# Moving the store of a K batch behind the loads of its turn in the first stage of an attention and feed-forward kernel

## The chip, the cores and the metric

The kernel runs on one core of a Trainium2 chip. The metric is the device time of one execution, in microseconds (us); lower is better.

## The reference, cut to what matters

A block of cross attention with rounded operands, followed by a feed-forward block. 1600 tokens of width 512 attend to 5776 context rows with 16 heads of width 32:

```python
q = (layernorm(x) @ Wq + bq) * scale      # 1600 x 512
k, v = split(cond @ Wkv + bkv)            # 5776 x 512 each
q, k = fq_sym(q, axis=-1), fq_sym(k, axis=-1)   # to 127 steps, per token and head
v = fq_sym(v, axis=keys)
attn = fq_unsigned(softmax(q @ k.T))
x = x + (attn @ v) @ Wp + bp
x = x + ffn(layernorm(x))                 # 512 -> 2 * 1408 -> 512, with rounding of its inputs
```

## The kernel before, in words

The program has an instruction stream for each engine; each runs its own stream in order, and waits on semaphores. Nearly every transfer is issued by SyncE (SP), in the order that its stream is written out. A wait in that stream holds back all that stands behind it.

The first stage makes two things at once. The 13 token tiles (turn t = 0 to 12, NT = 13) become Q rows: layernorm on VectorE, transposes and the product with Wq on TensorE, rounding on VectorE into QS, and a store of QS to a scratch tensor in HBM (line 405). The 46 context units of 128 keys (NU = 46) become K and V of head group 0, four units to a batch (NBT = 12 batches). SP loads unit k into CT, a ring of four buffers, once TensorE is done with unit k - 4 (line 302, semaphore s_ku). TensorE makes K and V of a unit in one of two PSUM banks, PK and PO in turn, so it starts unit k only when ScalarE has evicted unit k - 2 (line 534, s_kve; evictions on lines 711 and 713).

A K batch b goes through VectorE (the scale), GpSimd (`k_scale`), ScalarE (`k_round`), GpSimd (`k_parts`) and ScalarE (`k_high`). The last two write the three parts of K into KS, and SP stores KS to k_rows in HBM (`store_k`, line 318). There is one KS buffer. So `k_high(b)` (line 730) and the last step of `k_parts(b)` (line 1108) wait until the store of batch b - 1 has landed (s_kd).

The orders in which the engines go through a turn t:

- TensorE: Q product of tile t (line 569), transposes of tile t+1 (line 560), units 4t+4 to 4t+7.
- ScalarE: `x_sqrt(t+2)` (line 742), the copy of the transposes of tile t+1 into XNT (line 748), evictions of units 4t+4 to 4t+7, `k_high(t-1)`, `k_round(t)`.
- VectorE: layernorm of tile t+2 (which waits for `x_sqrt(t+2)`), the scales of batch t, rounding of Q tile t into QS (line 936).
- GpSimd: `k_scale(t)`, `k_parts(t-1)`.
- SP: `store_k(t-2)`, the load of token tile t+3, the loads of units up to 4t+9, a wait for QS of tile t, its store.

In turn 12 SP also loads the weights of head group 1 (`load_wg(1)`), the first four units of group 1, and issues three of the four transposing loads of head 0's K (`load_head(0, 1..3)`, line 374), the third of which needs nine stored batches. After the loop come the stores of the last batches, the fourth piece of head 0's K (which needs all of them landed), its Q (line 365), the transposing copies of V (line 427), and then the unit loads of the first attention steps (line 431). The attention has 200 steps (NA) in which TensorE, between the four chunks of scores of a step, also works on the units of later groups; it waits for those unit loads in its stream. The feed-forward block follows.

The queue of the first stage is written out by hand:

```python
for b in range(NT - 2, NBT):
    store_k(0, b)
load_head(0, NC_)
```

Of the kernel before, what the change touches and what calls it, by code (L numbers as in the profile page):

```python
# [44 lines left out]
NT = -(-TOK // P)  # L45
# [28 lines left out]
NBT = len(BATCH)  # L74
# [58 lines left out]
def build(nc, x, ctxt, ctxl, Wq, bq, Wkv, bkv, Wp, bp, w13T, w2T, norm_w, eye, Qd, Kd, Vd, Od, out):  # L133
    ctx = ExitStack()
    with ctx:
# [161 lines left out]
        def _(sp):  # L297
            def load_unit(g, u):
                k = g * NU + u
                n = unit_rows(u)  # L300
                if k >= RING:
                    sp.wait_ge(M["s_ku"], k - RING + 1)
                sp.dma_start(CT[k % RING][:, :, 0:n], ctxl if u == NU - 1 else ctxt[u]).then_inc(s_ct[k % RING], 16)
# [8 lines left out]
            def store_k(g, b):  # L312

                kb, us = g * NBT + b, BATCH[b]
                full = len(us) - (us[-1] == NU - 1)
                sp.wait_ge(M["s_kp"], kb + 1)
                sp.wait_ge(M["s_kh"], kb + 1)
                sp.dma_start(Kd[g, us[0] * P:(us[0] + full) * P].rearrange("(n p) h c -> p n (h c)", p=P),
                             KS[:, 0:full].rearrange("p n h c -> p n (h c)")).then_inc(M["s_kd"], 16)
                if full < len(us):  # L320
                    sp.dma_start(Kd[g, KEYS - ULAST:KEYS], KS[0:ULAST, full]).then_inc(M["s_kl"], 16)

            def load_wg(g):
                if g:
                    sp.wait_ge(M["s_ku"], g * NU)
                sp.dma_start(bk_b[:, g % 2, :], bkv[g * GC:(g + 1) * GC].partition_broadcast(P)).then_inc(M[f"s_bk{g % 2}"], 16)
                sp.dma_start(WG[:, :, 0, :], wkv_v[:, :, g * GC:(g + 1) * GC]).then_inc(M["s_wg"], 16)
                sp.dma_start(WG[:, :, 1, :], wkv_v[:, :, C + g * GC:C + (g + 1) * GC]).then_inc(M["s_wg1"], 16)
# [19 lines left out]
            def load_x(t):  # L348
                s = M[f"s_x{t % 2}"]
                if t >= 2:  # L350
                    sp.wait_ge(M["s_xn"], t - 1)
                if t < FULL:
                    sp.dma_start(XT[t % 2], x_v[t * P:(t + 1) * P, :]).then_inc(s, 16)
                else:
                    for part in range(2):
                        sp.dma_start(XT[t % 2][part * LAST:(part + 1) * LAST, :],
                                     x_v[t * P:TOK, :]).then_inc(s, 16)

            def load_head(h, piece):

                if piece == 0:
                    if h >= 3:

                        sp.wait_ge(M["s_qk"], NC_ * PAIRT * ((h - 3) // 2 + 1))
                    sp.dma_start_transpose(QT[h % 3].rearrange("p (a n) -> p a n", a=1), Qd[:, h, :]).then_inc(s_qt[h % 3], 16)
                    return
                c0, w = (piece - 1) * CHUNK, CW[piece - 1]
                if h % GH == 0:

                    batches = (c0 + w) // (NB * P) if piece < NC_ else NBT  # L370
                    sp.wait_ge(M["s_kd"], 16 * (NBT * (h // GH) + batches))
                    if piece == NC_:
                        sp.wait_ge(M["s_kl"], 16 * (h // GH + 1))
                sp.dma_start_transpose(KT[h % 3][:, c0:c0 + w].rearrange("p (a n) -> p a n", a=1),
                                       Kd[h // GH, c0:c0 + w, h % GH, :]).then_inc(s_kt[h % 3], 16)
# [11 lines left out]
            load_x(2)  # L387
            nxt = RING
            for t in range(NT):
                if 2 <= t:  # L390
                    store_k(0, t - 2)
                if t + 3 < NT:
                    load_x(t + 3)
                while nxt < min(NU, NB * t + 10):
                    load_unit(0, nxt)
                    nxt += 1
                if t == NT - 1:

                    load_wg(1)
                    for u in UNITS[-1]:  # L400
                        load_unit(*u)
                    for piece in range(1, NC_):
                        load_head(0, piece)
                sp.wait_ge(M["s_qs"], t + 1)
                sp.dma_start(Qd[t * P:(t + 1) * P], QS[t % 2]).then_inc(M[f"s_qd{t % 2}"], 16)
            for b in range(NT - 2, NBT):
                store_k(0, b)
            load_head(0, NC_)

# [84 lines left out]
            for s in range(NT + 3):  # L494
# [10 lines left out]
                if 0 <= s - 1 < NT:  # L505
                    t = s - 1
# [5 lines left out]
                if 0 <= s - 3 < NT:  # L512
                    t = s - 3
# [8 lines left out]
        def _(pe):  # L522
# [56 lines left out]
            def scores(i, c):  # L579

                n = NC_ * i + c
                _, segs = tile_of(i)
                if c == 0:
                    for h, *_r in segs:
                        pe.wait_ge(s_kt[h % 3], 16 * NC_ * (h // 3 + 1))
                        pe.wait_ge(s_qt[h % 3], 16 * (h // 3 + 1))
                if n >= 2:
                    pe.wait_ge(M["s_ev"], n - 1)
                for f in range(0, CW[c], 512):
                    w = min(512, CW[c] - f)  # L590
                    for h, q0, r, p0 in segs:
                        last = pe.matmul(PS[n % 2][p0:p0 + r, f:f + w], QT[h % 3][0:PARTS * HD, q0:q0 + r],  # L592
                                         KT[h % 3][0:PARTS * HD, c * CHUNK + f:c * CHUNK + f + w],
                                         start=True, stop=True)
                last.then_inc(M["s_qk"], 1)

            def values(i, part):

                _, segs = tile_of(i)
                g = i // PHASE  # L600
                h = segs[0][0] % GH
                w = HD * len(segs)
                pe.wait_ge(M["s_un"], NPV * i + part + 1)
                if part == 0:
                    if i % PHASE == 0:
                        for r in range(VRING if g else 0):
                            pe.wait_ge(s_vb[r], 16 * (NBT * g // VRING))
                        pe.wait_ge(M["s_vi"], 16 * len(VT_LO))
                    pe.wait_ge(*((M["s_pve"], i) if i else (M["s_kve"], NU + NB)))
                for u in range(*PV_PART[part:part + 2]):  # L610
                    last = pe.matmul(PO[:, 0:w], PT[i % 2][:, u, :].bitcast(F16),  # L611
                                     VI[g % 2][:, u, h * HD:h * HD + w], start=(u == 0), stop=(u == NU - 1))
                last.then_inc(M["s_pv"] if part == NPV - 1 else M["s_pvp"], 1)
# [467 lines left out]
        def _(gp):  # L1081
# [103 lines left out]
            for _, work, args in sorted(todo, key=lambda w: w[0]):  # L1185
                work(*args)
# [69 lines left out]
```

## Time and profile before

| | |
|---|---|
| median of 3 runs | 2016.73 us (2015.39 to 2017.24) |
| profiled execution, its own time | 2016.73 us |
| its span in the profile | 2014.9 us |
| busy share of the span | PE 86%, DVE 83%, POOL 74%, ACT 67% |
| chain that ended last, by engine | DVE 35%, PE 21%, issue 16%, POOL 15%, DMA 5% |

The span is what the profiler records between the first and the last instruction; the time is the whole execution, 1.8 us more. PE is TensorE's matmuls, PEld its weight loads, DVE VectorE, ACT ScalarE, POOL GpSimd, SPq the queue of SyncE. The first stage takes about the first 190 us of the span.

### The profile page before, as it was taken

Reading aid. Unit: us, or ns where it says so; the run is one execution under the profiler, and the core shown is the slowest. Engines: PE = TensorE matmul, PEld = TensorE weight load, DVE = VectorE, ACT = ScalarE, POOL = GpSimd, SP = SyncE. Lnnn points to the kernel's source line nnn. Section 1 sums busy time; section 2 is a strip of 40 time slices with the busy share of each in tenths; the row PEclk is TensorE's granted clock in tenths of the full one; section 3 lists DMA queues with packets and bytes.
Section 4 is the critical chain, followed back from the end, with each engine's and each line's share of the span. In section 5 each row is a group of like instructions: output and inputs, shape, how many; then the busy total and the mean of one; then the engine's idle time right before and its main releaser. Section 6 shows DMA issues by size and latency. Waiting matters only on the chain.

```text
span 2014.9 us, 40535 instructions
## 1 busy us (share of the span) xinstructions
PE 1729.9 (86%) x16230; PEld 1168.7 (58%) x16230; DVE 1682.1 (83%) x2664; ACT 1357.6 (67%) x1293; POOL 1499.8 (74%) x1182
## 2 busy tenths in 40 slices
PE   7995888898788888887888888788988897699996
PEld 6884666665556666565666664344444444467774
DVE  5775999999889999997899999899999997464552
ACT  2441888888678788886888888677777776322221
POOL 1342698988898888989889889988987977255453
PEclk9997999998989999898999996566556555799998
DMA  4656899999989999999799997978877766513311
GB/s 160 204 180 176 159 199 199 185 199 189 211 173 202 178 184 187 172 213 195 166 202 193 179 194 166 186 133 166 155 140 139 149 116 116 170 43 75 77 44 43
DMA packets 862442, 323.11 MB, mean 160 GB/s; under 512 B 789104, under 2 KB 817712, under 8 KB 862256
## 3 DMA queue, kind: packets, MB, share of 16 engines
q1 hardware_dynamic: 862256, 320.53, 76.1%
q8 instruction: 129, 2.11, 0.4%
q14 instruction: 57, 0.47, 0.1%
HBM read 80.87 MB, written 46.20 MB: 63 GB/s over the span
## 4 chain that ended last, share of the span: by engine, by line
DVE 35%; PE 21%; issue 16%; POOL 15%; DMA 5%; ACT 4%; SPq 3%; POOLq 0%; DVEq 0%; ACTq 0%
DVE S L966 32%; POOL PT L1154 9%; PE PS L653 6%; PE PS L592 6%; PE PK L687 3%; DMA PP<-Pr 3%; PE PK L670 2%; PE PK L539 2%; ACT Pr L790 1%; PE PO L611 1%; SPq L463 1%; POOL VQ L1123 1%; POOL KD L1102 1%; POOL VB L1126 1%; POOL KE L1105 1%
## 5 line engine op out<-in xcount | busy, mean ns | idle before, releaser
L966 DVE TENSOR_SCALAR_CACHE_REDUCE S<-PS,SQN 128x1536 f32<-128x1536 f32 (+1 forms) x768 | 1285.7, 1714 | 90.2 <-PE PS L592 73.9
L790 ACT ACTIVATE Pr<-S,MS 128x5888 uint8<-128x5888 f32 x200 | 1041.4, 5207 | 249.7 <-DVE MJ L981 174.6
L1154 POOL CAST PT<-PP 128x1536 uint16<-128x1536 uint8 (+1 forms) x800 | 1094.5, 1413 | 93.3 <-DMA PP<-Pr 92.0
L592 PE MATMUL PS<-KT,QT 96*128 96x512 bf16 (+1 forms) x2496 | 785.7, 446 | 118.1 <-DVE S L966 106.2
L611 PEld LDWEIGHTS PO<-VI,PT 128*128 128x128 f16 x9200 | 364.6, 102 | 360.9 <-issue 185.7
L611 PE MATMUL PO<-VI,PT 128*128 128x32 bf16 x9200 | 376.4, 183 | 96.1 <-ACT AO L776 61.7
L592 PEld LDWEIGHTS PS<-KT,QT 96*128 96x128 bf16 (+1 forms) x2496 | 215.2, 108 | 316.3 <-issue 183.2
L539 PE MATMUL PK<-WG,CT 128*128 128x128 f32 (+1 forms) x1272 | 226.8, 309 | 34.0 <-DMA CT<-ctxt 20.1
L541 PE MATMUL PK<-CT,WG 128*128 128x128 f32 (+1 forms) x1272 | 210.6, 293 | 0.0
L539 PEld LDWEIGHTS PK<-WG,CT 128*128 128x128 f32 (+1 forms) x1272 | 178.0, 204 | 37.7 <-DMA CT<-ctxt 21.6
L541 PEld LDWEIGHTS PK<-CT,WG 128*128 128x128 f32 x1272 | 166.5, 193 | 1.3 <-issue 0.3
L1090 POOL TENSOR_TENSOR KB<-KB,kam 128x512 f32<-128x512 f32 (+1 forms) x48 | 48.6, 1012 | 147.4 <-DVE kam L884 147.4
L653 PE MATMUL PS<-W,XIF 128*128 128x512 f32 (+3 forms) x624 | 144.1, 387 | 3.6 <-POOL XIF L1209 3.6
L653 PEld LDWEIGHTS PS<-W,XIF 128*128 128x128 f32 (+1 forms) x624 | 114.2, 187 | 30.7 <-issue 5.4
L711 ACT ACTIVATE KB<-PK 128x128 f32<-128x128 f32 (+1 forms) x159 | 42.7, 269 | 91.8 <-PE PK L541 78.9
L1102 POOL TENSOR_TENSOR KD<-KE,kam 128x512 f32<-128x512 f32 (+1 forms) x48 | 50.6, 1055 | 70.7 <-ACT KE L724 70.7
L687 PE MATMUL PK<-W,IQF 128*128 128x512 f32 (+1 forms) x286 | 72.0, 409 | 14.5 <-POOL IQF L1203 11.5
L842 ACT ACTIVATE TG<-G 128x1408 f32<-128x1408 f32 (+1 forms) x13 | 17.9, 1377 | 79.9 <-DVE G L1043 79.9
L687 PEld LDWEIGHTS PK<-W,IQF 128*128 128x128 f32 (+1 forms) x286 | 54.5, 192 | 29.3 <-POOL IQF L1203 12.4
L1043 DVE SCALAR_TENSOR_TENSOR G<-PS,sc,TG 128x1408 f32<-128x1408 f32 (+1 forms) x13 | 21.9, 1682 | 52.3 <-PE PS L653 52.3
L546 PE MATMUL PK<-bk_b,e 128*128 128x128 f32 (+1 forms) x318 | 64.2, 285 | 0.0
L966 DVE DVE_READ_ACCUMULATOR S<-PS,SQN 128x1 f32 x768 | 63.8, 83 | 0.0
(125 smaller groups left out, 1417.5 us busy)
## 6 DMA issues: line engine op xcount, KB each, us to landing
CT<-ctxt SPq DMA_DIRECT2D x180, 256.0 KB, 3.3
k_rows<-KS SPq DMA_DIRECT2D x44, 512.0 KB, 3.9
v_rows<-VS SPq DMA_DIRECT2D x33, 256.0 KB, 3.8
VQ<-v_rows SPq DMA_DIRECT2D x33, 256.0 KB, 3.8
q_rows<-QS SPq DMA_DIRECT2D x13, 512.0 KB, 2.6
W13F<-w13T SPq DMA_DIRECT2D x16, 352.0 KB, 4.4
attn_out<-AO SPq DMA_DIRECT2D x8, 416.0 KB, 5.2
PP<-Pr SPq DMA_TRANSPOSE x200, 6.0
```

Of the source, the lines that this page charges most:

```text
L539: pe.matmul(bank[0:n, 0:GC], CT[k % RING][:, d, 0:n], WG[:, d, 0, :], start=(d == 0), stop=False)
L541: last = pe.matmul(bank[:, GC:GC + n], WG[:, d, 1, :], CT[k % RING][:, d, 0:n], start=(d == 0), stop=(d == NK - 1))
L546: pe.matmul(bank[0:n, 0:GC], e0[:, 0:n], bk_b[:, g % 2, :], start=False, stop=True)
L592: last = pe.matmul(PS[n % 2][p0:p0 + r, f:f + w], QT[h % 3][0:PARTS * HD, q0:q0 + r], KT[h % 3][0:PARTS * HD, c * CHUNK + f:c * CHUNK + f ...
L611: last = pe.matmul(PO[:, 0:w], PT[i % 2][:, u, :].bitcast(F16), VI[g % 2][:, u, h * HD:h * HD + w], start=(u == 0), stop=(u == NU - 1))
L653: last = pe.matmul(PS[half][0:n, f:f + w], XIF[:, c, 0:n], W13[:, c, a, half * FF + f:half * FF + f + w], start=(c == 0 and a == 0), stop= ...
L687: last = pe.matmul(PK[0:n, :], IQF[:, k, 0:n], W2[:, k, a, :], start=(k == 0 and a == 0), stop=(k == NF - 1 and a == WPARTS - 1))
L790: act.activation(Pr[i % 2].rearrange("p t q b -> p t b q"), S[i % 2].rearrange("p (t b q) -> p t b q", b=2, q=P), ACT.Exp, bias=MS[:, i % ...
L966: v.tensor_scalar(S[i % 2][:, c * CHUNK:c * CHUNK + CW[c]], PS[n % 2][:, 0:CW[c]], neg_step, None, ALU.mult, ALU.min, accum_out=MN[:, i % ...
L1090: gp.tensor_tensor(KA, KA, kam[:, kb % 2, 1, 0:m].unsqueeze(2).to_broadcast([P, m, HD]), ALU.mult).then_inc(M["s_kn"], 1)
L1102: gp.tensor_tensor(v3(KD), v3(KE), kam[:, kb % 2, 0, 0:m].unsqueeze(2).to_broadcast([P, m, HD]), ALU.mult).then_inc(M["s_k6"], 1)
L1154: gp.tensor_copy(PT[i % 2][:, 2 * t0:2 * t1, :].rearrange("p (t b) q -> p t b q", b=2), PP[i % 2][:, t0:t1, :].bitcast(U8).rearrange("p t ...
```

## The change

In each turn the store of a K batch is moved from the head of the turn to behind the loads, just ahead of the wait for QS, and it is the store of batch t-3 in place of batch t-2. The loop after the turns starts one batch earlier. The same transfers are issued, in another order.

```diff
             for t in range(NT):
-                if 2 <= t:
-                    store_k(0, t - 2)
                 if t + 3 < NT:
                     load_x(t + 3)
                 while nxt < min(NU, NB * t + 10):
@@
                         load_unit(*u)
                     for piece in range(1, NC_):
                         load_head(0, piece)
+                if 3 <= t:
+                    store_k(0, t - 3)
+
                 sp.wait_ge(M["s_qs"], t + 1)
                 sp.dma_start(Qd[t * P:(t + 1) * P], QS[t % 2]).then_inc(M[f"s_qd{t % 2}"], 16)
-            for b in range(NT - 2, NBT):
+            for b in range(NT - 3, NBT):
                 store_k(0, b)
             load_head(0, NC_)
```

## Rows read from the trace of the kernel before

**Rows 1.** Busy time in stretches: us, PE, PEld, DVE, ACT, POOL, granted clock, DMA.
```profile
40.00:60.00 20.00, 20.00 (x159) 18.04 (x158) 15.75 (x29) 7.22 (x21) 9.32 (x8) 1.00 0.43 145
...
120.00:140.00 20.00, 20.00 (x139) 16.31 (x138) 14.33 (x30) 9.16 (x25) 7.76 (x7) 1.00 0.66 222
```

**Rows 2.** Waits of SP's queue from 20 to 150 us: total, times, longest.
```profile
SPq L303 <- PE PK L541: 26.6, 11, 5.5
...
SPq L303 <- PE PO L541: 18.3, 11, 1.7
```

**Rows 3.** Timeline of SP in turn 6: start, duration, what it issues.
```profile
95.30 0.34 SPq L405 DMA_DIRECT2D q_rows<-QS  x1
97.54 0.39 SPq L318 DMA_DIRECT2D k_rows<-KS  x1
...
103.78 0.33 SPq L303 DMA_DIRECT2D CT<-ctxt  x1
107.21 0.34 SPq L405 DMA_DIRECT2D q_rows<-QS  x1
```

**Rows 4.** Timeline of TensorE in turn 6: the start of unit 30.
```profile
103.59 1.06 PE L539 MATMUL PK<-WG,CT 128*128 128x128 f32 x8
```

**Rows 5.** Timeline of ScalarE, from k_high(4) to the eviction of unit 28.
```profile
96.32 0.63 ACT L736 ACTIVATE KS<-KD 128x512 bf16<-128x512 bf16 x1
...
98.55 0.19 ACT L742 ACTIVATE sd<-mv 128x1 f32<-128x1 f32 x1
99.77 0.60 ACT L748 ACTIVATE XNT<-PS 128x512 f32<-128x512 f32 x1 [1.03 <-PE PS L560]
...
101.95 0.36 ACT L713 ACTIVATE VF<-PK,BV 128x128 f32<-128x128 f32 x1
```

**Rows 6.** Timeline of VectorE: Q tile 6 is written to QS.
```profile
106.22 0.96 DVE L936 TENSOR_SCALAR QS<-QG 128x1536 bf16<-128x1536 f32 x1
```

**Rows 7.** Timeline of GpSimd: the last step of k_parts(4).
```profile
92.63 1.37 POOL L1111 TENSOR_TENSOR KS<-KE 128x512 bf16<-128x512 f32 x1
```

**Rows 8.** The twelve K stores of group 0 (line 318), from issue to landing.
```profile
DMA to landing us min/median/max: 3.0/3.4/3.7
```

**Rows 9.** Timeline of SP at the end of the first stage.
```profile
154.86 0.34 SPq L405 DMA_DIRECT2D q_rows<-QS  x1
...
159.81 0.33 SPq L405 DMA_DIRECT2D q_rows<-QS  x1
164.61 0.38 SPq L318 DMA_DIRECT2D k_rows<-KS  x1
165.03 0.50 SPq L326 DMA_DIRECT2D bk_b<-bkv  x1
...
176.71 0.58 SPq L405 DMA_DIRECT2D q_rows<-QS  x1
177.40 0.37 SPq L318 DMA_DIRECT2D k_rows<-KS  x1
...
181.16 1.22 SPq L374 DMA_TRANSPOSE KT<-k_rows  x1
...
191.34 2.51 SPq L303 DMA_DIRECT2D CT<-ctxt  x4
```

**Rows 10.** Timelines of ScalarE and VectorE there: two waits for a landing.
```profile
167.64 0.42 ACT L736 ACTIVATE KS<-KD 128x256 bf16<-128x256 bf16 x1 [2.55 <-DMA k_rows<-KS]
...
180.74 0.28 DVE L954 MEMSET S<- 128x112 f32 x2 [4.03 <-DMA q_rows<-QS]
```

**Rows 11.** Timeline of TensorE: its first instructions after two long gaps.
```profile
172.60 2.08 PE L539 MATMUL PK<-WG,CT 128*128 128x128 f32 x8 [12.66 <-DMA CT<-ctxt]
...
194.69 1.22 PE L539 MATMUL PK<-WG,CT 128*128 128x128 f32 x4 [6.43 <-DMA CT<-ctxt]
```

**Rows 12.** Stretches after those gaps: us, PE busy, granted clock, DMA share, GB/s.
```profile
176.00:178.00 2.00, 2.00 (x18) 0.93 1.10 200
...
200.00:202.00 2.00, 1.69 (x12) 0.95 0.00 0
```

## The prediction

> **What bounds the kernel now.** I read the page first, for where in the span the changed lines run: the first 190 us, ahead of the attention. Then the busy time in stretches for that stage: from 40 to 140 us, in all five stretches of 20 us, TensorE is busy for the whole 20 us at full clock [rows 1]. Then the waits of SP's queue: the unit loads (line 303) wait for TensorE to free a CT buffer, 26.6 + 18.3 us in all [rows 2]. They follow TensorE; it doesn't wait for them. Last, the timelines of each engine over one turn and over the end of the stage. A turn takes 107.21 - 95.30 = 11.91 us [rows 3], which is TensorE's work.
>
> The end of the stage is another matter. From 165.03 to 191.34 us SP issues almost without a break [rows 9], and TensorE then waits for what SP issues last, the unit loads of line 431, until 194.69 us [rows 11]. The attention behind it is a long run of equal steps, so what delays the issue at 191.34 delays the end of the kernel by as much. There SP's order is the path.
>
> **The change, part by part.** No instruction is added or removed; SP's order is all that changes.
>
> *The loads go earlier.* The store of batch t-2 no longer holds them: in turn 6 it held SP from 95.64 to 97.54 us, about 2 us [rows 3]. But the loads are hidden under a busy TensorE [rows 1], and the last two of a turn wait for TensorE anyway. Gain: nothing. Its price if the cover is gone would be those 2 us a turn.
>
> *The store goes later.* This is the part that costs. In turn 6 the store of batch 4 left at 97.54 us, just as its data was ready (k_high(4) starts at 96.32 and takes two activations of 0.63 us that overlap a little, [rows 3, 5]). Now it stands in turn 7, behind the load of unit 37, which waits for TensorE to finish unit 33. Two engines wait for it: k_high(5) on ScalarE and the last step of k_parts(5) on GpSimd, since KS is one buffer. Behind k_high on ScalarE are queued k_round, x_sqrt, the copy to XNT, and the eviction of unit 32; and TensorE may not start unit 34 before that eviction. So a loop closes within the turn. In general: unit 4t+5 done, load of unit 4t+9, store t-3, landing, k_high(t-2) and what follows on ScalarE up to the eviction of unit 4t+4, unit 4t+6. TensorE stands still for all of it. No link waits for another turn, so the order still runs to its end; it is just serial.
>
> The gap of one turn, counted from the end of unit 4t+5:
>
> - Load issue: TensorE goes on to the next unit at 103.59 and SP issues at 103.78, 0.33 long [rows 3, 4]: 0.2 + 0.35, store issued at 0.55.
> - Landing: 3.0 to 3.7 us for the twelve stores [rows 8]. It now follows a load of 256 KB on the same queue; I take 3.5, with up to 4.4 as the bound above.
> - ScalarE from k_high to x_sqrt: 98.55 - 96.32 = 2.23; then 0.1 for x_sqrt, 0.60 for XNT and, with their overlap, 0.5 for the eviction of one unit [rows 5]: 3.4.
> - TensorE picks up: 0.1.
>
> Sum 7.6 us; with the bounds, 7.1 to 8.5. Before, these ScalarE steps lay beside TensorE's units.
>
> To this comes TensorE's clock. After 12.66 us of idleness it resumed at 172.60 at the low level (half of the full one), and was at the full one only in the stretch 176 to 178; after 6.43 us it resumed at 194.69, low until 200 to 202 [rows 11, 12]. So some 3.6 to 5.4 us at half speed follow a long gap, which costs 1.8 to 2.7 us. I take 2.0, towards the denser work of the first case, as the units in this stage are dense. The Trainium skill (TensorE: Matmul & The Clock Gate, "HAM oscillation") says that a loop that waits for a DMA in every turn can pay the return to the low clock in every turn. With it the sum below is some 76 us, without it 64; the two gaps above agree with it.
>
> One turn then costs 9.6 us more (21.5 in place of 11.91). VectorE is no tighter bound: x_sqrt at 98.55 leads to QS done at 107.18, 8.6 us [rows 5, 6], so Q and the loads of the next turn leave at about 15 us after the end of unit 4t+5, well inside 21.5.
>
> How many turns? The loads of units run in turns up to 9 (unit 45 is the last), the first moved store is in turn 3. Turns 3 to 8 are whole ones: 6 x 9.6 = 57.6 us. Bounds: 6 x (7.1 + 1.4) = 51 and 6 x (8.5 + 2.7) = 67.
>
> *Turn 9 and the end of the stage*, counted from the end of unit 41, which before is at 103.59 + 3 x 11.91 = 139.3 us; the issue at 191.34 is at 52.0 on this scale. After the change:
>
> - Store 6 at 0.9, landed and x_sqrt(11) at about 6.4; QS(9) 8.6 later, 15.0; Q(9), then store 7 at 15.4, landed at about 19.
> - k_high(8), x_sqrt(12) at 21.3; QS(10) at 29.9; Q(10), store 8 at 30.4, landed 34.0. So from here the path goes through VectorE and SP, and TensorE's clock matters little.
> - k_high(9), k_round(10), XNT of tile 12 at 36.9; its Q product is slow at the low clock, done by about 42.5.
> - SP: Q(11) follows Q(10) after 159.81 - 154.86 = 4.95 us [rows 9], at 34.8. No store is ahead now: load_wg, four unit loads and three transposing loads take 176.71 - 165.03 = 11.7 us, to 46.7. Nine stores have landed by then, so the third piece does not hold.
> - Store 9 only now, at 46.7, behind the transposing loads. It lands like Q(12) did from there: issued 176.71, landed before 180.74, 4.0 us [rows 9, 10]: 50.7.
> - The last step of k_parts(10), 1.4 us [rows 7]; store 10 at 52.1. It lands as the earlier one, issued at 164.61 and seen by ScalarE at 167.64, 3.0 to 3.5 us [rows 9, 10]: 55.4. Q(12) is out by then (42.5 and at most 8.6).
> - k_high(11), two activations of half length [rows 10]: store 11 at 56.3.
> - From store 11 to the fourth piece 181.16 - 177.40 = 3.8, and from there to the unit loads 191.34 - 181.16 = 10.2 [rows 9]: 70.2.
>
> So 70.2 - 52.0 = 18.2 us more, bounds 14 and 22 (each landing 0.4 us off, and the Q product). Where before the last three batches left as they became ready, now two of them are serialised behind the transposing loads: that is where store 9, 10 and 11 are late.
>
> **Sum.** 57.6 + 18.2 = 75.8 us. The profiled execution took 2016.73 us, which is also the median of the runs, so the forecast is 2092.5 us, 3.8% slower.
>
> **The rivals.**
>
> - *TensorE's clock doesn't fall in the gaps.* The gaps recur and the work between them is dense; a gap of 7.6 us is between the two seen, which speaks against it. 6 x 7.6 + 18.2 = 64 us: 2080.5.
> - *The clock stays low through whole turns.* Then 11.9 us of TensorE work takes 23.8: 6 x (11.9 + 7.6) + 20 = 137 us, 2154. Against it: after both gaps the clock came back while TensorE worked [rows 12].
> - *The turns are unharmed, only the end is.* It needs stores that leave without waiting for TensorE. Then load_wg starts at 160.2 and is done with its transposing loads at 171.9; store 9, landing at 175.9, store 10 at 177.4, landing 180.8, store 11 at 181.7 in place of 177.4: 4.3 us, 2021. Against it: the waits of the loads for TensorE [rows 2], which now stand ahead of the store.
> - *The other side: faster.* The mechanism is the head start at the end of the stage. SP reaches load_wg after Q(11) at 160.2 in place of 165.03, and all up to 191.34 follows 4.8 us earlier: 2012. It decides only if the stores of batches 9 to 11 find KS free in time, that is if the last of them is issued by 177.40 - 4.8 = 172.6 us. By the reckoning just above it is 9 us too late for that even with unharmed turns.
>
> **How the numbers follow.** The forecast, in which the gap closes in every turn and the clock falls: 0.76. Clock doesn't fall 0.12, stays low 0.04, only the end 0.05, faster 0.03. The predicted time is that of the first, 2092.5. The range goes down over the second case and its lower gap (6 x 7.1 + 16 = 59, 2075.5), and up to the upper bounds 67 + 22 = 89 (2105.7): 2075 to 2106. The measurement of this kernel can't tell less than 0.2%, 4 us, from no change. Faster 0.03; the case of 4.3 us stands at that edge, so half of it is "same", 0.03; slower 0.94.
>
> **What the profile after would show.** If right: from about 68 to 140 us TensorE is no longer busy throughout; a gap of some 7.6 us in each of seven turns, ended by ScalarE's eviction (line 713), and ScalarE's k_high waits for k_rows<-KS. Turns of 21.5 us between stores of Q. Granted clock at half after each gap. The first attention scores some 76 us later, and from there on the same steps in the same time. If the gaps are there at full clock, only the clock was wrong. If stretches of 20 us still show TensorE at 20.00, the loop doesn't close and the argument has failed. What else could make it wrong: a landing much longer than 3.5 us behind the unit load, or attention steps that make good the late start.

## The result, and the profile after

| | median | lowest to highest |
|---|---|---|
| before | 2016.99 us | 2015.39 to 2018.69 |
| after | 2089.05 us | 2088.52 to 2094.88 |

The ratio of after to before is 1.0364 (95% interval 1.0343 to 1.0384): the change makes the kernel slower. By the medians it is 72.1 us; the forecast was 75.8. The profiled execution of the changed kernel took 2093.51 us with a span of 2091.7, 76.8 us above that of before. What follows reads that execution. Lines behind the diff are one number higher than before.

First the busy time in the two stretches that answer to [rows 1] (from 60 us here, since 40 to 60 lies ahead of the first moved store): us, then PE, PEld, DVE, ACT, POOL, the granted clock, the DMA share and GB/s.

```profile
60.00:80.00 20.00, 12.36 (x71) 10.24 (x70) 4.89 (x13) 4.26 (x12) 3.61 (x4) 0.77 0.35 119
120.00:140.00 20.00, 14.62 (x84) 12.46 (x84) 7.12 (x15) 2.26 (x8) 4.27 (x4) 0.84 0.36 119
```

TensorE was at 20.00 of 20; now it stands still for 38% of the first of these stretches and 27% of the second, and every other engine does less in the same time too. Who waits for whom, from 60 to 210 us: total, times, longest.

```profile
POOL KS L1112 <- DMA k_rows<-KS: 98.9, 7, 15.5
DVE sd L906 <- ACT sd L743: 94.3, 7, 14.8
ACT KS L737 <- DMA k_rows<-KS: 80.7, 7, 11.7
...
PE PK L540 <- ACT VF L714: 53.8, 7, 7.9
```

The last line is the cost: seven gaps of TensorE, 7.7 us in the mean, each ended by an eviction of ScalarE (line 714). The third names what ScalarE waits for before it: in the same seven turns it waits for a K store to land. GpSimd waits for the same landings (first line), but ScalarE's work behind them, shown next, doesn't stop for GpSimd, so that wait is not a link of the loop. Now one turn of the loop, link by link. SP's queue:

```profile
104.96 0.34 SPq L406 DMA_DIRECT2D q_rows<-QS  x1
105.34 0.43 SPq L353 DMA_DIRECT2D XT<-x  x1
105.82 6.49 SPq L303 DMA_DIRECT2D CT<-ctxt  x4
112.41 0.39 SPq L318 DMA_DIRECT2D k_rows<-KS  x1
126.52 0.34 SPq L406 DMA_DIRECT2D q_rows<-QS  x1
```

The store is issued at 112.41, right behind the last of four unit loads, which had to wait for TensorE. ScalarE, in the same turn:

```profile
116.34 0.63 ACT L737 ACTIVATE KS<-KD 128x512 bf16<-128x512 bf16 x1 [11.71 <-DMA k_rows<-KS]
116.88 0.61 ACT L737 ACTIVATE KS<-KE 128x512 bf16<-128x512 bf16 x1
117.40 0.61 ACT L720 ACTIVATE KI<-KB 128x512 int8<-128x512 f32 x1
118.04 0.63 ACT L725 ACTIVATE KE<-KI 128x512 f32<-128x512 int8 x1
118.58 0.19 ACT L743 ACTIVATE sd<-mv 128x1 f32<-128x1 f32 x1
118.67 0.58 ACT L749 ACTIVATE XNT<-PS 128x512 f32<-128x512 f32 x1
119.15 0.27 ACT L712 ACTIVATE KB<-PK 128x128 f32<-128x128 f32 x1
119.31 0.37 ACT L714 ACTIVATE VF<-PK,BV 128x128 f32<-128x128 f32 x1
```

It had been idle for 11.71 us when the store landed, and then works off eight activations without a pause until the eviction that TensorE wants, 3.3 us later. These are the same activations that stood beside TensorE's units in [rows 5]. TensorE, over that gap and the next:

```profile
119.82 2.05 PE L540 MATMUL PK<-WG,CT 128*128 128x128 f32 x8 [7.87 <-ACT VF L714]
...
142.38 2.05 PE L540 MATMUL PK<-WG,CT 128*128 128x128 f32 x8 [7.77 <-ACT VF L714]
```

Eight products take 2.05 us after the gap and 1.06 in [rows 4]. The granted clock over it, in stretches of 2 us (us, PE busy, granted clock, DMA share, GB/s):

```profile
112.00:114.00 2.00, 0.00 (x0) 1.00 0.34 91
114.00:116.00 2.00, 0.00 (x0) 0.79 0.87 310
116.00:118.00 2.00, 0.00 (x0) 0.50 0.00 0
...
122.00:124.00 2.00, 2.00 (x11) 0.50 0.00 0
124.00:126.00 2.00, 2.00 (x13) 0.65 0.00 0
126.00:128.00 2.00, 2.00 (x11) 1.00 0.34 133
```

The clock drops to its low level, 1.2 GHz, during the gap, and is back at 2.4 GHz some 5.6 us after TensorE resumed. Read in stretches of 1 us, that took between 3.0 and 5.7 us in the seven turns, 4.4 in the mean of the first six. Last, the end of the stage on SP, which answers to [rows 9]:

```profile
201.23 0.57 SPq L318 DMA_DIRECT2D k_rows<-KS  x1
214.42 0.35 SPq L406 DMA_DIRECT2D q_rows<-QS  x1
214.87 0.38 SPq L318 DMA_DIRECT2D k_rows<-KS  x1
228.68 0.33 SPq L406 DMA_DIRECT2D q_rows<-QS  x1
229.11 0.38 SPq L318 DMA_DIRECT2D k_rows<-KS  x1
234.85 0.33 SPq L406 DMA_DIRECT2D q_rows<-QS  x1
235.23 0.43 SPq L326 DMA_DIRECT2D bk_b<-bkv  x1
...
247.27 0.53 SPq L318 DMA_DIRECT2D k_rows<-KS  x1
...
252.68 4.73 SPq L318 DMA_DIRECT2D k_rows<-KS  x2
257.46 0.42 SPq L321 DMA_DIRECT2D k_rows<-KS  x1
259.05 1.23 SPq L374 DMA_TRANSPOSE KT<-k_rows  x1
...
269.44 2.53 SPq L303 DMA_DIRECT2D CT<-ctxt  x4
```

The unit loads that start the attention go from 191.34 to 269.44, 78.1 us later. 61.0 of it arise up to the end of unit 41 (the load of the last unit follows it and goes from 139.52 to 200.52), 17.1 behind it.

### The profile page after: what moved, and what is told of

It reads as the page before. It is cut to its first block, busy times and chain, and to the rows that moved or that the text cites. A ratio compares the mean times of both kernels' runs of the same rounds, so it can differ in the third digit from the quotient of the medians.

```text
span 2091.7 us, 40535 instructions
## 1 busy us (share of the span) xinstructions
PE 1750.2 (84%) x16230; PEld 1183.8 (57%) x16230; DVE 1674.7 (80%) x2664; ACT 1355.6 (65%) x1293; POOL 1497.3 (72%) x1182
## 4 chain that ended last, share of the span: by engine, by line
DVE 34%; PE 26%; POOL 13%; issue 12%; DMA 7%; ACT 5%; SPq 3%; POOLq 0%; DVEq 0%; ACTq 0%
DVE S L967 30%; POOL PT L1155 8%; PE PS L593 6%; PE PS L654 5%; DMA PP<-Pr 3%; PE PK L540 3%; PE PK L688 3%; DMA k_rows<-KS 2%; PE PS L570 2%; PE PK L671 2%; ACT Pr L791 2%; PE PK L542 2%; PE PO L612 1%; POOL VQ L1124 1%; SPq L464 1%
## 5 line engine op out<-in xcount | busy, mean ns | idle before, releaser
L540 PE MATMUL PK<-WG,CT 128*128 128x128 f32 (+1 forms) x1272 | 233.6, 316 | 85.3 <-ACT VF L714 56.4
L540 PEld LDWEIGHTS PK<-WG,CT 128*128 128x128 f32 (+1 forms) x1272 | 183.4, 210 | 90.8 <-issue 70.0
L542 PE MATMUL PK<-CT,WG 128*128 128x128 f32 (+1 forms) x1272 | 215.3, 298 | 0.0
L542 PEld LDWEIGHTS PK<-CT,WG 128*128 128x128 f32 x1272 | 171.5, 199 | 1.3 <-issue 0.5
L1112 POOL TENSOR_TENSOR KS<-KE 128x512 bf16<-128x512 f32 (+1 forms) x48 | 50.0, 1041 | 128.5 <-DMA k_rows<-KS 124.4
L737 ACT ACTIVATE KS<-KD 128x512 bf16<-128x512 bf16 (+1 forms) x48 | 29.2, 609 | 116.7 <-DMA k_rows<-KS 113.5
```

Of the source, the lines that this page charges most:

```text
L540: pe.matmul(bank[0:n, 0:GC], CT[k % RING][:, d, 0:n], WG[:, d, 0, :], start=(d == 0), stop=False)
L542: last = pe.matmul(bank[:, GC:GC + n], WG[:, d, 1, :], CT[k % RING][:, d, 0:n], start=(d == 0), stop=(d == NK - 1))
L1112: gp.tensor_tensor(KS[:, 0:n, :, 2 * HD:3 * HD].rearrange("p n h d -> p (n h) d"), v3(KE), top(KE), ALU.subtract).then_inc(M["s_kp"], 1)
```

## The experiments

Each ratio is to the kernel before on the same chip, with its 95% interval.

**Half of the change: the place behind the loads.**

```diff
-                if 3 <= t:
-                    store_k(0, t - 3)
+                if 2 <= t:
+                    store_k(0, t - 2)
...
-            for b in range(NT - 3, NBT):
+            for b in range(NT - 2, NBT):
```

(against the changed kernel)

> Only half of the change: the store stands behind the loads, as in the changed kernel, but it is still the store of batch t-2. Theory (the loop closes only through both halves): in turn 6 the store of batch 4 then leaves behind the load at 103.78 us, at about 104.2, and lands at about 107.7, while k_high(5) asks for it at 108.23. So no gap in TensorE's turns, 11.9 us a turn. At the end load_wg starts at 160.2; store 10 leaves behind the transposing loads at 171.9, lands at 175.9, store 11 leaves at about 176.8 in place of 177.4: 2016 to 2017 us in all. Rival (the place behind the loads is by itself what costs, the lag of one batch adds little): gaps of some 7.6 us in each turn, over 2070 us.

Measured: 2014.52 us, before 2017.93, ratio 0.9985 (0.9972 to 0.9999). Busy time of TensorE as before, 20.00 in all five stretches from 40 to 140 us; one of them:

```profile
120.00:140.00 20.00, 20.00 (x138) 16.27 (x137) 13.42 (x29) 9.16 (x26) 8.39 (x8) 1.00 0.56 185
```

SP's store of batch 4, and ScalarE's k_high of batch 5, with no wait ahead of it:

```profile
104.30 0.40 SPq L318 DMA_DIRECT2D k_rows<-KS  x1
```

```profile
108.32 0.63 ACT L737 ACTIVATE KS<-KD 128x512 bf16<-128x512 bf16 x1
```

The store lands within the 4.0 us between the two. So the place behind the loads by itself costs nothing; the rival falls. GpSimd does wait for the landings there (29.8 us in eight turns), and between 55 and 140 us no engine waits for GpSimd. The time is 1.5 us below the range of the expectation, as the gain at the end is larger than forecast: the unit loads leave at 189.23 in place of 191.34. Store 11 leaves at 176.82, 0.6 us earlier as expected, but SP sees it landed at 178.78, 2.0 us later, against 3.8 us in [rows 9].

**The other half: one batch later, ahead of the loads.**

```diff
-                if 2 <= t:
-                    store_k(0, t - 2)
+                if 3 <= t:
+                    store_k(0, t - 3)
...
-            for b in range(NT - 2, NBT):
+            for b in range(NT - 3, NBT):
```

(against the kernel before)

> The other half: the store stays ahead of the loads, but it is the store of batch t-3. Theory: the store of batch 4 leaves in turn 7 at 107.6 and lands at 111.0, while k_high(5) asks for it at 108.23. ScalarE is then 2.9 us late, which TensorE's units don't feel (unit 34 asks for its eviction at 115.5), but VectorE does: landing, k_high to x_sqrt 2.2, x_sqrt to QS 8.6, store of Q 0.4, store of K and its landing 3.5 make 14.7 us, against a turn of 11.9. So 2.8 us a turn in some nine turns, small gaps and full clock, and 4 to 8 at the end: 2016.7 + 25 + 6 = 2048, 2035 to 2055. Rival (the loop needs the unit loads in it, the lag alone is free): 2016 to 2021.

Measured: 2037.64 us, ratio 1.0100 (1.0075 to 1.0125). SP:

```profile
104.65 0.34 SPq L405 DMA_DIRECT2D q_rows<-QS  x1
105.09 0.54 SPq L318 DMA_DIRECT2D k_rows<-KS  x1
...
119.27 0.34 SPq L405 DMA_DIRECT2D q_rows<-QS  x1
119.71 0.39 SPq L318 DMA_DIRECT2D k_rows<-KS  x1
```

A turn takes 14.6 us, where 14.7 was forecast: the loop here is landing, ScalarE, VectorE's QS, the store of Q, the next store of K. TensorE's gaps that an eviction ends are 0.8 to 2.9 us; the clock fell behind two of the six, where the expectation had it at full throughout. The first softmax starts 25.1 us later than before (228.41, before 203.34), the last 20.0 (1720.73, before 1700.76). What made the 5 us between isn't shown. The rival, that the lag alone is free, falls.

So neither half costs what the whole does: 0 and 20 us against 72. Together they close a loop that contains TensorE's units as well.

**The changed kernel with two KS buffers.**

```diff
-        KS = tmp("KS", [NB, GH, P], BF16)
+        KS = ring("KS", 2, [NB, GH, P], BF16)
...
-                if kb:
-                    act.wait_ge(M["s_kd"], 16 * kb)
+                if kb >= 2:
+                    act.wait_ge(M[f"s_kd{kb % 2}"], 16 * (kb // 2))
```

(and the same on GpSimd, with a semaphore for each buffer, and both buffers filled with zeros at the start)

> The changed kernel with two KS buffers, so that k_high and k_parts of a batch wait for the store of the batch two before it. All the rest is the order of the changed kernel. Theory (the one KS buffer closes the loop): that store landed in the turn before, no gaps, 11.9 us a turn; at the end store 9 and 10 leave at 171.9 and 172.9, store 11 at about 177: 2015 to 2018 us. Rival (what costs is SP's order as such, for instance transfers that queue behind others): about the changed kernel's 2089.

Measured: 2014.52 us, 0.5 us below the expected range, ratio 0.9989 (0.9974 to 1.0004). TensorE is at 20.00 of 20 us again:

```profile
120.00:140.00 20.00, 20.00 (x138) 16.32 (x137) 13.49 (x29) 9.16 (x26) 8.47 (x8) 1.00 0.58 185
```

With SP's order of the changed kernel untouched, one buffer more takes away all of the loss. Its control:

**The kernel before with two KS buffers.**

> The kernel before with two KS buffers: the control of the changed kernel with two. Before, the wait for KS shows only once, 2.5 us of ScalarE at batch 11, beside transposing loads that SP issues until 176.71. So no gain: 2016 to 2017.5. If the two buffers alone bring more than 1 us, the reading of the run with both has to be corrected by it.

Measured: 2019.68 us, before 2016.96, ratio 1.0013 (1.0000 to 1.0025). The two buffers bring nothing by themselves. The time is above the expected range, by the medians 2.7 us above before, which the first softmax doesn't show yet (203.51); where it comes from isn't settled. So the single KS buffer is the link without which the new order is harmless.

**The changed kernel with TensorE kept busy in the gap.** Eight products that nothing reads:

```diff
+                    if n_ == 1 and 3 <= t <= 9:
+                        for _ in range(8):
+                            pe.matmul(PS[0][:, C:2 * C], WQ[:, 0, 0:P], WQ[:, 0, :], start=True, stop=True)
```

> The changed kernel with eight added products of 512 columns, whose result nothing reads, in TensorE's stream behind unit 4t+5 in turns 3 to 9. At 0.86 us each they take 6.9 us and lie in the gap of 7.2 to 7.9 us, so nothing waits for them. Theory (the low clock after the gap is on the path): the clock stays at the full level, each of seven turns is 1.8 to 2.7 us shorter, about 15 us: 2074, 2069 to 2079. Rival (the low clock costs nothing, since the loop runs through ScalarE and SP): 2089 as the changed kernel.

Measured: 2081.48 us, ratio 1.0323 (1.0294 to 1.0353), the changed kernel's being 1.0364 (1.0343 to 1.0384), timed apart from it. TensorE in a turn, with the eight added products in the first row (the profile records two instructions for each, hence x16):

```profile
129.12 7.03 PE L579 MATMUL PS<-WQ 128*128 128x512 f32 x16
137.15 1.13 PE L540 MATMUL PK<-WG,CT 128*128 128x128 f32 x8 [1.00 <-ACT VF L717]
```

```profile
120.00:140.00 20.00, 19.00 (x102) 12.89 (x101) 8.27 (x18) 4.80 (x14) 4.32 (x5) 1.00 0.37 119
```

The clock stays at its full level, 2.4 GHz, and TensorE resumes at 137.15 with eight products in 1.13 us. The loop is otherwise the same. Stores of turns 3 and 9 are at 68.89 and 189.97, 20.2 us a turn, in the changed kernel at 68.89 and 201.23, 22.1 us. So the low clock costs 1.9 us a turn in six turns. My expectation counted seven turns: turn 9 has its gap too, but behind it the path runs through VectorE. The median is above the expected range, by more than that one turn; the profiled execution, 2076.19 us, is in it. In the profiles the first softmax starts 10.7 us earlier than in the changed kernel (271.09, there 281.79).

**The changed kernel and the filled gap again, on one chip.**

> The changed kernel unaltered, on one chip with the filled gap, since the two were timed apart so far: 1.036 times the kernel before, 2086 to 2095 us.

> The changed kernel with the filled gap again, beside the changed kernel itself. By the first trace of it the stores of K in turns 3 to 9 are 20.2 us apart in place of 22.1, so six turns are 1.9 us shorter each, 11 us; turn 9 brings nothing, since from there the path goes through VectorE: 11 us below the changed kernel. Rival (the attention gives part of it back): 6 to 9 us below.

Measured: 2098.20 us, ratio 1.0396 (1.0374 to 1.0419), and 2079.27 us, ratio 1.0306 (1.0280 to 1.0333). The unaltered kernel itself came out above the range that I gave it. In the two profiles the K stores of turns 3 and 9 are 22.4 and 20.1 us a turn apart, the first softmax starts 11.4 us apart (281.98 and 270.60), near the 11 reckoned, and the spans are 11.9 us apart (2096.4 and 2084.5). The medians are 18.9 us apart, which neither the theory nor the rival had: the profiled execution with the filled gap took 2086.24 us, 7 us more than its median. What makes these 7 us isn't settled. That the low clock is on the path is shown; its price is 11 us at the first softmax in both pairs of profiles, and 8 to 19 us in the medians.

**Only the end.** Turns up to 9 as before, then as in the changed kernel.

```diff
+                if 2 <= t <= 9:
+                    store_k(0, t - 2)
...
-                if 3 <= t:
+                if 11 <= t:
                     store_k(0, t - 3)
```

(against the changed kernel)

> Turns up to 9 have the order of the kernel before, turns 10 to 12 and the end that of the changed kernel (store 8 in turn 11, store 9 behind the transposing loads in turn 12, stores 10 and 11 behind Q). Theory: no gaps; load_wg at 160.2, transposing loads done at 171.9, store 9 lands at 175.9, store 10 leaves at 177.4, store 11 at 181.7 in place of 177.4: 4.3 us more, 2021, 2019 to 2023. Rival (SP's head start of 4.8 us at load_wg wins): 2012. Second rival (the end alone makes the 18 us that the forecast gives it): 2035.

Measured: 2020.12 us, ratio 1.0018 (1.0005 to 1.0031), which is 3.6 us; the first softmax is 3.35 us late (206.69). SP's head start doesn't win, as the stores behind it are late: the unit loads leave at 194.73 in place of 191.34. The 18 us don't come from the order at the end alone; that they need the late VectorE and ScalarE of turns 9 to 11 is argued from the trace of the changed kernel. This run also prices the third rival of the prediction.

**A version that beats both: unit loads ahead of V.** On the kernel before:

```diff
+            for s in range(3):
+                for g, u in UNITS[s]:
+                    load_unit(g, u)
             for n, lo in enumerate(VT_LO):
                 sp.wait_ge(M["s_vt"], n + 1)
...
-            for s in range(3):
-                for g, u in UNITS[s]:
-                    load_unit(g, u)
```

> The kernel before, with the unit loads of the first attention steps issued ahead of the three transposing copies of V in place of behind them. Theory (SP's issue is the path at the end of the stage): they leave at about 184.1 to 185.5 in place of 191.34, TensorE doesn't wait until 194.69, and V isn't asked for until the fourth step: 5 to 7 us faster, 2010 to 2012. Rival (attention steps have slack that takes this up, so a late start costs nothing): 2016.7.

Measured: 2008.64 us, before 2016.96, ratio 0.9963 (0.9950 to 0.9977): 7.5 us faster by the ratio, 8.3 by the medians, a little more than expected. TensorE between the first two chunks of scores:

```profile
187.48 0.81 PE L592 MATMUL PS<-KT,QT 96*128 96x512 bf16 x3
188.36 0.68 PE L539 MATMUL PK<-WG,CT 128*128 128x128 f32 x4
188.88 0.81 PE L592 MATMUL PS<-KT,QT 96*128 96x512 bf16 x3
```

The gap of 6.43 us of [rows 11] is gone, and the low clock behind it. The first softmax is 8.1 us earlier, the last 8.2 (1692.61). So what is saved at the end of this stage does arrive at the end of the kernel, which the account of the changed kernel also rests on.

**Head 0's K loads and the weights of group 1 early, too.**

```diff
-                if t == NT - 1:
...
+                if t == NT - 3:
+                    load_head(0, 1)
+                    load_head(0, 2)
+                if t == NT - 2:
+                    load_head(0, 3)
                     load_wg(1)
                     for u in UNITS[-1]:
                         load_unit(*u)
-                    for piece in range(1, NC_):
-                        load_head(0, piece)
```

> The one with early unit loads, and besides the first two transposing loads of head 0's K in turn 10, the third, the weights of group 1 and its first four units in turn 11, where SP only waits for QS. Theory: of the 11.7 us between 165.03 and 176.71 none is left on the path; store 11 leaves at about 169 in place of 177.4; then 7 to 9 us more than the run with early unit loads brings, in all 12 to 16 us faster: 2001 to 2005. Rival (the transposing loads crowd the DMA queue or the clock falls, and the path goes elsewhere): no faster than the run with early unit loads alone.

Measured: 2006.96 us, ratio 0.9950 (0.9932 to 0.9969). The first softmax is 12.5 us earlier than before (190.85), but the gain in time is only 10.0 us, short of the 12 to 16 expected and not clearly more than with early unit loads alone. ScalarE shows two waits that held the start:

```profile
170.94 0.42 ACT L737 ACTIVATE KS<-KD 128x256 bf16<-128x256 bf16 x1 [5.83 <-DMA k_rows<-KS]
...
176.79 0.28 ACT L712 ACTIVATE KB<-PK 128x128 f32<-128x128 f32 x1 [5.13 <-DVE S L955]
```

Store 10, issued at 164.63, landed only after 6.3 us, behind a transposing load, 1.5 MB of weights and units and a Q tile that were issued from 155.77 on; and ScalarE's evictions waited for two small fills at the end of VectorE's work on V. The next run moves the cause of each.

**The same with all three K loads in turn 10, the rest in turn 11, and the fills early.**

```diff
+                if t == NT - 3:
+                    for piece in range(1, NC_):
+                        load_head(0, piece)
+                if t == NT - 2:
                     load_wg(1)
                     for u in UNITS[-1]:
                         load_unit(*u)
...
+                if n == 0:
+                    v.wait_ge(M["s_qd0"], 16 * (-(-NT // 2)))
+                    v.wait_ge(M["s_qd1"], 16 * (NT // 2))
+                    for a in range(2):
+                        v.memset(S[a][:, KEYS:KP], PAD_SCORE).then_inc(M["s_pad"], 1)
```

> The kernel before with early unit loads, all three transposing loads of head 0's K in turn 10, weights and first units of group 1 in turn 11, and VectorE's two small fills of S (line 954) behind the first part of its work on V in place of the last. Theory: the store of batch 10 no longer queues behind those loads and lands at about 168 in place of 170.9, store 11 leaves at 169.5, ScalarE may evict the first units of group 1 from 172 in place of 176.8, the first scores start at about 179.5 in place of 187.45. 12 to 16 us faster than before: 2001 to 2005. Rival (it is VectorE's or TensorE's own work that ends last there): no better than the run with the head loads early, about 2007.

Measured: 2001.41 us, before 2018.10, ratio 0.9912 (0.9890 to 0.9933): the best of all. Store 10 landed after 3.9 us and ScalarE's evictions start at 172.21 in place of 176.79; how much each of the two moves brings was not run apart. The first scores start at 178.73, in place of 187.45, and now wait for Q:

```profile
178.73 0.81 PE L592 MATMUL PS<-KT,QT 96*128 96x512 bf16 x3 [1.58 <-DMA QT<-q_rows]
```

The first softmax starts 16.1 us earlier than before (187.26).

## Why the prediction was right

The measured time lies in its range, and the mechanism is the one forecast. By its own steps:

- **The loads, earlier, gain nothing.** Right: with the stores behind the loads and nothing else changed, TensorE is as busy as before, 20.00 of 20 us.
- **The loop through the store.** Right in its place and its links: seven gaps, in turns 3 to 9, ended by the eviction. The two halves of the change and the two KS buffers show that it needs the late store, the loads ahead of it and the single buffer together.
- **The gap of 7.6 us.** Measured 7.2 to 7.9, mean 7.7. Within it the landing took 3.9 us (112.41 to 116.34) where I took 3.5, and ScalarE's part 3.3 where I took 3.4.
- **The clock, 2.0 us a turn.** Undersized. A turn is 22.06 us ((201.23 - 68.89) / 6); less 11.91 and 7.7 it leaves 2.4. The low stretch behind a gap lasted 4.4 us in the mean of these turns, half of which, 2.2, is lost; I had taken a value near the short one of the two in [rows 11] for all. With the gap filled, turns are 1.9 us shorter in one pair of profiles and 2.3 in the other; a remaining gap of 1 us stays. (The lower bound of the range put 1.4 us here, where its own rows give 1.8; nothing measured came near either.) The Trainium skill (TensorE: Matmul & The Clock Gate, "HAM oscillation") tells of a loop in which every turn pays the return to the low clock. This trace agrees: each of the seven turns paid.
- **Six turns, 57.6 us.** Measured 61.0; most of the 3.4 us more is the clock's term, the rest the gap's.
- **The end, 18.2 us.** Measured 17.1. The order of events was right to within 2 us each (store 7 at 14.6 on the scale of the prediction, forecast 15.4; store 8 at 28.8 for 30.4; store 9 at 46.9 for 46.7; store 10 at 52.4 for 52.1; the unit loads at 69.1 for 70.2). Missized was the step from store 11 to the fourth piece: 3.8 us by [rows 9], but about 2.0 here. Before, store 11 (128 KB) was issued 0.7 us behind Q tile 12's 512 KB and landed after 3.5 us; here nothing but store 10, already landed, was ahead of it, and it landed after 1.7. The forecast of the steps erred both ways, so that 17.1 for 18.2 is in part errors that cancel.
- **The sum carried through to the end.** Nearly. In the profiled execution 78.1 us at the unit loads are 76.8 in the time. But other executions took less, down to 2088.5, and timed again the changed kernel took 2098.2. Two profiled executions of the same changed kernel reach the first softmax at 281.79 and 281.98, but the last at 1778.61 and 1782.63: single steps of the attention differ by up to 2.5 us with both signs, with no difference in the program. So single profiles can't tell what the attention adds or gives back by a few us. That the medians give 72.1 and the profile 76.8 I can't attribute further.
- **The rivals.** The clock does fall, and does return within each turn, so the first and second rival are out; a head start at the end does not win, and the end alone costs 3.6 us for the 4.3 forecast.

## What to carry to other kernels

When a store is moved behind loads that wait for a compute engine, ask who waits for the store's buffer: with a single buffer its landing becomes part of a loop with that engine, and everything that stood beside it is now added up. Two moves that cost 0 and 20 us alone cost 72 together, so the turn has to be walked through with both. And look for where the issuing queue itself is the path, here the last 26 us before the attention: moving what isn't wanted yet (the V copies) behind what is (the unit loads), and issuing what is ready into the queue's idle stretches, brought 0.9% (with two small fills of VectorE moved as well), where moving loads ahead under a busy engine brought nothing.

## What the runs showed of the hardware

- The landing of a store went with what was issued ahead of it. The twelve K stores of the kernel before landed after 3.0 to 3.7 us [rows 8], one behind a unit load after 3.9. Store 10 took 3.0 before, 6.3 with a transposing load, weights and units from 155.77 us ahead of it, and 3.9 with the transposing load a turn earlier and the rest 1.4 us earlier. The store of the last batch (128 KB) landed after 3.5 us behind a Q tile and after 1.7 with nothing in flight ahead of it.
- A gap of 7.7 us took TensorE's clock to the low level in every turn. Behind the shorter gaps of the run with the lag alone the first eight products took 1.13 us, near the 1.06 of full clock. But behind two of them, of 2.43 and 2.91 us, the clock fell only 1.2 and 1.4 us after TensorE had resumed, and stayed low for some 3.4 us; behind two others of 2.63 and 2.38 us it did not. The first of the two, and the stretch behind it with the granted clock at 0.68:

```profile
97.96 1.13 PE L539 MATMUL PK<-WG,CT 128*128 128x128 f32 x8 [2.43 <-ACT VF L713]
```

```profile
100.00:104.00 4.00, 4.00 (x24) 3.87 (x24) 3.79 (x8) 0.66 (x3) 2.54 (x3) 0.68 0.00 0
```

- Single steps of the attention last up to 2.5 us more or less from one execution to the next, also of one and the same program, so that a few us at the end can't be read off one profile: a saving of 12.5 us at the first softmax was 10.0 in the time in one run, and one of 8.1 was 7.5 to 8.3 in another.
